# Decoder layer on one core: gate masks as fused instructions on VectorE, all sixteen low parts of the expert chunks on GpSimd

**Profile.** One profiled execution on the slowest core, in us unless ns is written; L12 is line 12 of the kernel. 1 busy time (PEld: TensorE's weight loads), 2 busy tenths in 40 slices (PEclk: granted clock), 3 DMA queues, 4 the chain that ended last, 5 costly groups with the idle time before them and its releaser, 6 DMA issues.

```text
span 823.2 us, 16883 instructions
## 1 busy us (share of the span) xinstructions
PE 707.0 (86%) x5442; PEld 494.7 (60%) x5442; DVE 642.1 (78%) x1602; ACT 378.4 (46%) x716; POOL 561.8 (68%) x566
## 2 busy tenths in 40 slices
PE   2563898989898998989899998989999898989792
PEld 1242575757575675757576675757576575757571
DVE  5649678887879787887879788887978888787772
ACT  1240444455454544455454455455454455445452
POOL 8126677877778696777768597777778697763452
PEclk9999799999999998999999899999899999999996
DMA  3854342324243422324243333324342332302000
GB/s 106 227 169 152 119 156 80 142 82 171 91 163 110 150 90 93 140 78 172 90 162 108 111 108 106 145 71 162 107 162 84 109 134 84 124 14 105 14 14 13
DMA packets 57657, 92.97 MB, mean 113 GB/s; under 512 B 5392, under 2 KB 45200, under 8 KB 55568
## 3 DMA queue, kind: packets, MB, share of 16 engines
q1 hardware_dynamic: 57616, 92.45, 33.7%
HBM read 74.86 MB, written 17.04 MB: 112 GB/s over the span
## 4 chain that ended last, share of the span: by engine, by line
POOL 26%; PE 25%; issue 21%; DVE 21%; ACT 3%; DMA 2%; POOLq 1%; DVEq 1%; SPq 0%; ACTq 0%
POOL hid_l L436 8%; POOL picked L408 7%; POOL picked L410 5%; DVE hid L754 5%; DVE smax L686 4%; PE ps_moe L852 3%; PE ps_hid L841 3%; PE ps_moe L853 3%; PE ps_moe L855 3%; DVE hid_l L734 2%; POOL x2b L459 2%; PE ps_hid L843 2%; PE ps_hid L842 2%; POOL picked L420 2%; PE ps_score L895 2%
## 5 line engine op out<-in xcount | busy, mean ns | idle before, releaser
L542 ACT ACTIVATE hid_h<-hid 128x512 fp32r<-128x512 f32 x256 | 159.9, 630 | 235.8 <-DVE hid L754 234.9
L754 DVE SCALAR_TENSOR_TENSOR hid<-ps_hid,gates 128x512 f32<-128x512 f32 x256 | 175.6, 686 | 67.1 <-POOL hid_l L436 37.5
L436 POOL TENSOR_TENSOR hid_l<-hid,hid_h 128x512 fp32r<-128x512 f32 x128 | 164.0, 1281 | 91.1 <-ACT hid_h L542 51.5
L841 PE MATMUL ps_hid<-x1h,win_h 128*128 128x512 f32 x256 | 112.9, 441 | 15.1 <-DVE hid L754 10.6
L852 PE MATMUL ps_moe<-hid_h,wout_h 128*128 128x512 f32 x256 | 121.9, 476 | 0.0
L408 POOL TENSOR_SCALAR picked<-ge 128x256 f32<-128x256 int32 x128 | 109.5, 855 | 7.6 <-DMA ge<-in_gate_e 2.2
L855 PE MATMUL ps_moe<-hid_l,wout_h 128*128 128x512 f32 x256 | 105.8, 413 | 2.4 <-POOL hid_l L436 2.0
L410 POOL TENSOR_TENSOR picked<-picked,gw 128x256 f32<-128x256 f32 x128 | 99.8, 780 | 10.7
L853 PE MATMUL ps_moe<-hid_h,wout_l 128*128 128x512 f32 x256 | 105.4, 412 | 0.0
L734 DVE TENSOR_TENSOR hid_l<-hid,hid_h 128x512 fp32r<-128x512 f32 x128 | 95.9, 749 | 9.5 <-ACT hid_h L542 8.1
L842 PE MATMUL ps_hid<-x1h,win_l 128*128 128x512 f32 x256 | 101.9, 398 | 0.0
(11 more groups left out here) (94 smaller groups left out, 1040.7 us busy)
## 6 DMA issues: line engine op xcount, KB each, us to landing
gates<-gate_dram SPq DMA_DIRECT2D x16, 2048.0 KB, 7.2
k_stack<-k_dram SPq DMA_DIRECT2D x16, 384.0 KB, 3.5
k_heads<-k_dram SPq DMA_DIRECT2D x64, 96.0 KB
q_stack<-q_dram SPq DMA_DIRECT2D x16, 384.0 KB, 3.6
q_heads<-q_dram SPq DMA_DIRECT2D x64, 96.0 KB
xt<-in_x_t SPq DMA_DIRECT2D x16, 256.0 KB, 3.0
k_dram<-k_parts SPq DMA_DIRECT2D x16, 256.0 KB, 2.0
q_dram<-q_parts SPq DMA_DIRECT2D x16, 256.0 KB, 2.0
```

Source lines behind the costliest of these rows:

```text
L436: nc.gpsimd.tensor_tensor(hid_l[:, c % HB, :], hid[:, c % HB, :], hid_h[:, c % HP, :].bitcast(F32), ALU.subtract).then_inc(low_odd, 1)
L542: nc.scalar.activation(hid_h[:, c % HP, :], hid[:, c % HB, :], ACT.Copy).then_inc(high_done, 1)
L754: nc.vector.scalar_tensor_tensor(out=hid[:, c % HB, :], in0=ps_hid[c % 2][:], scalar=0.0, in1=gates[:, s.eu, c // 2, :], op0=ALU.max, op1= ...
L841: nc.tensor.matmul(ps_hid[c % 2][:], win_h[:, w], x1h[:, s.eu, :], start=True, stop=False)
```

**Timings so far.**

| | before |
|---|---|
| time, median of 3 runs | 826.13 us (824.54 to 827.72) |
| the profiled execution: its own time, its span | 825.02 us, 823.2 us |
| busy: TensorE, VectorE, ScalarE, GpSimd | 707.0, 642.1, 378.4, 561.8 us |
| chain that ended last, by engine | GpSimd 26%, TensorE 25%, issue 21%, VectorE 21% |
| mean granted TensorE clock | 0.961 |
| reciprocal roots `ln_rs` on GpSimd (L404) | 48, mean 1.28 us |
| tree of sums `picked` on GpSimd (L420) | 80, mean 1.10 us, the first and largest of each block 2.79 us |
| VectorE busy from 456 to 749 us | 238.0 of 293 us |

**Computes.**

```python
x = layernorm(x + attention(x))                       # 16 heads of 8, a bias that depends on the key's position
h = relu(einsum('edi,bsi->bsed', proj_in, x))         # 8 experts, 256 hidden units each
o = einsum('eid,bsed->bsei', proj_out, h)
onehot = one_hot(ensembles, 8)                        # 64 expert numbers for each token
gate = einsum('bks,bkse->bse', weights, onehot)       # sum of the 64 weights by expert
x = layernorm(x + einsum('bsei,bse->bsi', o, gate))
x = layernorm(x + ffn(x))                             # one of 8 matrices, chosen at run time
```

**Modification.** The mask and its product become one `scalar_tensor_tensor` for each expert on VectorE. All sixteen low parts go to GpSimd, those of chunks 1, 3, 5, 7, 9, 11 and 13 at the head of the next slot, the others at the end of their own. The slots of the picks are 0, 2, 4, 5, 6, 7 and 9; those of the tree stay at 8, 11, 12 and 14. One semaphore counts all low parts.

```diff
-PICK_SLOTS = {1: (0, 1), 2: (2,), 4: (3, 4), 6: (5, 6), 8: (7,)}
+PICK_SLOTS = {0: (0,), 2: (1,), 4: (2,), 5: (3, 4), 6: (5,), 7: (6,), 9: (7,)}
 TREE_SLOTS = {8: (0,), 11: (1,), 12: (2, 3), 14: (4,)}
-LOW_LAST = (5,)
-POOL_FIRST = (1, 3, 11, 13)
+POOL_FIRST = (1, 3, 5, 7, 9, 11, 13)
 # GpSimd
-            def pick_expert(s, e):
-                nc.gpsimd.tensor_scalar(picked[:, e, :, :], ge[:, s.pu, :, :], float(e), None, ALU.is_equal).then_inc(eq_done, 1)
-                pool.wait_ge(eq_done, E * s.pb + e + 1)
-                nc.gpsimd.tensor_tensor(picked[:, e, :, :], picked[:, e, :, :], gw[:, s.pu, :, :], ALU.mult).then_inc(picked_done, 1)
...
                 for c in range(SLOTS):
-                    if s.experts and c % 2 == 0 and c > 0 and c - 1 in POOL_FIRST:
+                    if s.experts and c > 0 and c - 1 in POOL_FIRST:
                         low_part(s, c - 1)
...
                     if s.project:
-                        for e in PICK_SLOTS.get(c, ()):
-                            pick_expert(s, e)
                         for n in TREE_SLOTS.get(c, ()):
                             sum_gates(s, n)
...
-                    if s.experts and c % 2 == 1 and c not in POOL_FIRST:
+                    if s.experts and c not in POOL_FIRST:
                         low_part(s, c)
 # VectorE
+            def pick_expert(s, e):
+                if e == 0:
+                    if due(s.pb):
+                        dve.wait_ge(gate_done, s.pb)
+                    dve.wait_ge(ld_gate[s.pu], 32 * s.ph + 32)
+                nc.vector.scalar_tensor_tensor(out=picked[:, e, :, :], in0=ge[:, s.pu, :, :], scalar=float(e),
+                                               in1=gw[:, s.pu, :, :], op0=ALU.is_equal, op1=ALU.mult).then_inc(picked_done, 1)
...
-            def low_part(s, c):
-                dve.wait_ge(high_done, NC * s.eb + c + 1)
...
-                nc.vector.tensor_tensor(hid_l[:, c % HB, :], hid[:, c % HB, :],
-                                        hid_h[:, c % HP, :].bitcast(F32), ALU.subtract).then_inc(low_even, 1)
...
-                        if due(NC // 2 * s.eb + c // 2):
-                            dve.wait_ge(low_odd if c % 2 else low_even, NC // 2 * s.eb + c // 2)
+                        if due(NC * s.eb + c + 1 - HB):
+                            dve.wait_ge(low_done, NC * s.eb + c + 1 - HB)
                         nc.vector.scalar_tensor_tensor(out=hid[:, c % HB, :], in0=ps_hid[c % 2][:], scalar=0.0,
...
-                    if s.experts and c % 2 == 1 and c not in LOW_LAST:
-                        low_part(s, c - 1)
...
+                    if s.project:
+                        for e in PICK_SLOTS.get(c, ()):
+                            pick_expert(s, e)
```

More of the change, by code:

```diff
@@ L243, in decoder_layer @@
         xb_done = sem("xb_done")
-        eq_done = sem("eq_done")
         picked_done = sem("picked_done")
@@ L259, in decoder_layer @@
         high_done = sem("high_done")
-        low_even, low_odd = sem("low_even"), sem("low_odd")
+        low_done = sem("low_done")
         moe_done, pe_moet = sem("moe_done"), sem("pe_moet")
@@ L436, in low_part @@
                 nc.gpsimd.tensor_tensor(hid_l[:, c % HB, :], hid[:, c % HB, :], hid_h[:, c % HP, :].bitcast(F32),
-                                        ALU.subtract).then_inc(low_odd, 1)
+                                        ALU.subtract).then_inc(low_done, 1)
             def step(s):
[L440 to L443, removed]
                 if s.attend:
@@ L727, in shift @@
                                                op0=ALU.mult, op1=ALU.mult).then_inc(ln_shifted[n], 1)
-            def low_part(s, c):
-                dve.wait_ge(high_done, NC * s.eb + c + 1)
-                if due(NC * s.eb + c + 1 - HB):
-                    dve.wait_ge(pe_moe, NC * s.eb + c + 1 - HB)
-                nc.vector.tensor_tensor(hid_l[:, c % HB, :], hid[:, c % HB, :],
-                                        hid_h[:, c % HP, :].bitcast(F32), ALU.subtract).then_inc(low_even, 1)
             def step(s):
@@ L815, in step @@
                                                 ALU.subtract).then_inc(x1l_done, 1)
-                    if s.experts and c % 2 == 1 and c in LOW_LAST:
-                        low_part(s, c - 1)
             pipeline(dve, step, need_rest, setup)
@@ L853, in expert_out @@
                 nc.tensor.matmul(ps_moe[:], wout_l[:, w], hid_h[:, c % HP, :], start=False, stop=False)
-                pe.wait_ge(low_odd if c % 2 else low_even, NC // 2 * b + c // 2 + 1)
+                pe.wait_ge(low_done, NC * b + c + 1)
                 nc.tensor.matmul(ps_moe[:], wout_h[:, w], hid_l[:, c % HB, :], start=False,
```

**Estimate beforehand.** No engine alone was taken to bound the middle; instruction order on VectorE and GpSimd and when `hid` may start did. Gains up to 4.8 us against waits of 5.3 left steps about level, the ends added 2 to 4: 828 us, range 812 to 845.

**After the run.** The edit cost 2.6% of the run time.

| | before | changed |
|---|---|---|
| time, median | 825.99 us (4 runs) | 847.45 us (4 runs, 846.77 to 848.90) |
| ratio, 95% interval | | 1.0261 (1.0237 to 1.0285), 21.5 us more |
| the profiled execution: its own time, its span | 825.02 us, 823.2 us | 847.46 us, 845.7 us |
| waits of `hid` for a low part made on GpSimd | 37.5 us | 86.3 us |

The lines of the changed kernel's page. The low parts (L428) and `hid` (L741) answer to the earlier trace rows; the fused picks (L699) stand in the place of L408 and L410 there.

What follows compares the result with a forecast made beforehand.

Steps and rivals of the forecast that it cites:

- slower as the likeliest side: Whole kernel: slower by over 0.5% at chance 0.43, against faster 0.34 and within 0.5% 0.23.
- The two new waits: `hid` 10 waits for low part 8 behind the first sum, 3.2 us; `hid` 14 for low part 12, some 1.7 us.
- up to 4.8 us a step: Each step: about 2.5 us less VectorE work, plus 2.3 us of `hid` waits for odd low parts behind picks.
- new waits of 5.3: Each step: 3.2 us before `hid` 10, some 1.7 us before `hid` 14 and 0.4 us for chunk 4.
- the steps come out about level: Middle steps: gain up to 4.8 us against waits of 5.3 us, level within half a microsecond.
- 2.5 us of the gain: VectorE in each of 16 steps: about 2.5 us lighter, from ending some 30 to 50 us lighter in all.
- the sum first (3.2 us): `hid` 9 to `hid` 10: low part 8 behind the tree's first sum, about 5.9 us where it was 2.7.
- the root second (1.7 us): Slot 12: low part behind the reciprocal root, which needs statistics made after `hid` 13; some 1.7 us more before `hid` 14.
- Chunk 4: One of the new waits in each step, put at 0.4 us.
- The two ends: Start: picks added to a loaded VectorE; end: even low parts 1.28 instead of 0.75 us; 2 to 4 us more.
- The other side: Stall behind the sum mostly absorbed: 1 us or more gained each step, 811 us; faster by over 0.5% had 0.34.

**Why the prediction was wrong.**

The prediction said 828 us, 812 to 845, with slower as the likeliest side; the kernel took 847.45 us, 2.6% slower and 2.5 us outside the range. The side was right and the loss far too small.

**The main cause.** On GpSimd, the low part of chunk 12 stands behind the reciprocal root of the first layer norm. The root waits for statistics that VectorE makes after `hid` 13, so the low part, whose input was ready, came 1.8 us too late for `hid` 14 in each step. With these two instructions swapped and nothing else changed, the kernel took 819.70 us, 27.8 us less than the changed kernel and 0.9% less than the kernel before. That is more than the whole loss of 21.5 us.

**What moved, right.** The low parts took 1.29 us on GpSimd (forecast 1.28), the picks 0.50 us on VectorE (0.35 to 0.5), and VectorE ended 50 us lighter (30 to 50). GpSimd ended 61 us lighter, more than forecast, as its 48 reciprocal roots also took 12 us less in all and the sums of its tree 5 us less. The two new waits were named at their slots, and each was there: `hid` 9 to `hid` 10 took 5.3 us (forecast 5.9, before 2.7; the first sum took 2.4 us and not 2.8), and `hid` 13 to `hid` 14 took 1.3 us more than before (1.7).

**The step that failed: a gain of "up to 4.8 us a step" set against new waits of 5.3, so that "the steps come out about level".** The gain was mis-sized. The kernel in which low part 8 stands ahead of the first sum and low part 12 ahead of the root on GpSimd has the gain without the two waits: its step took 44.87 us where it had been 46.40 before. That is a gain of 1.53 us, where the prediction had 4.8 less 0.4 for chunk 4. The changed kernel's step took 47.93 us, so the two waits together cost 3.06 us a step, where it had 4.9. Both terms were too large, the gain by 2.9 us and the waits by 1.8. What was lost is the difference, 1.53 us a step or 23 us over 15 steps, where half a microsecond was allowed for. 2.5 us of the gain was the work that VectorE lost, counted as time. VectorE did lose 50 us of work, but its idle time in front of `hid` rose by 50 us: it reached the next wait earlier. By `hid` 9, ahead of both new waits, the changed kernel had gained 1.0 us a step. A kernel with the picks on VectorE and the low parts left alone confirms it from the other side: VectorE busier by 30 us, time lower by 1.1%. What bounds the step once both waits are gone was not tried; in the chain of work that ended last, TensorE's share rose from 25% before to 44% in the changed kernel and 53% with both low parts ahead.

**The weights of the two waits were wrong too.** The prediction put the sum first (3.2 us) and the root second (1.7 us). Curing the first alone, by making low part 8 before the first sum or the last pick in slot 7 instead of 9, gave 845.06 and 844.70 us, 2 to 3 us back. With the root cured as well, 805.07 us. The first wait is followed by work that has other inputs to wait for: 1.2 of the 2.1 us saved came back before `hid` 14, and 0.5 behind it, where the granted clock was lower (0.68 instead of 0.79). With the root cured as well only the 1.2 us came back.

**The clock was no term of the prediction, and part of the root's wait is paid through it.** The stretch from `hid` 14 to the next `hid` 0 took 7.9 us a step in the mean with the root's wait and without it, but not for one reason. Compared at full clock it was some 0.7 us shorter behind the wait (6.6 us against 7.3 us, in the second step and in the fourteenth), with less left for TensorE to do in it (27 matmuls instead of 34). The granted clock was lower there, 0.79 against 0.94 in the mean, 2 of 13 steps at full clock against 9, and that took the 0.7 us back. So of the 1.9 us a step that the swap saves ahead of `hid` 14, an estimated 1.2 us are the wait's own and 0.7 us the lower clock behind it. This split is read from steps of two profiled executions; no run changed the clock alone.

**Chunk 4**, whose low part now stands on GpSimd too, was put at 0.4 us a step; the gaps behind `hid` 4 and `hid` 5 grew by 0.3 and 0.6 us.

**The two ends** of the kernel, ahead of the first `hid` and from the last step on, were put at 2 to 4 us more. The start gained 4.7 us, where a loss was forecast: the picks' 13.1 us a block were gone from GpSimd, and with the picks alone moved the first `hid` came 3.1 us earlier. The last step lost 4.0 us. Together they were near zero.

**The other side**, 811 us "if the stall behind the sum is mostly absorbed", named how that stall behaved: with the root's wait left in, curing it gave only 2 to 3 us. The 811 us did not come, as the root's wait was not absorbed.

**What to carry to other kernels.**

When work moves to an engine with a fixed order, look at each instruction that it lands behind and ask when that one's input comes; what is ready goes first, and an idle row of the receiving engine with ready work behind it is the thing to search for. Less work on an engine that waits is not time; only the waits that end later or earlier are. Two waits in one loop need not be additive, as here (2 to 3 us, 27.8 us, and 42.4 us for both), so an edit that cures one has to be judged with the other cured too. Price a gain in the same way as a loss: by the wait that it ends, and not by the work that it removes. Here a change that lost 2.6% gained 2.7% with two pairs of instructions swapped.

**What the runs showed of the hardware.**

A VectorE instruction with two inputs in SBUF can last as long as what GpSimd is doing, however small it is. The shift over 4 columns took 0.16 us at the least and 1.26 us at the most in the changed kernel with low part 8 put ahead of the first sum. Here it ran from 449.62 to 450.71 us, and GpSimd's low part from 449.41 to 450.68:

```profile
449.62 1.09 DVE L723 SCALAR_TENSOR_TENSOR ln_shift<-ln_mv,ln_rs 128x4 f32<-128x4 f32 x1
449.41 1.27 POOL L428 TENSOR_TENSOR hid_l<-hid,hid_h 128x512 fp32r<-128x512 f32 x1
```

All 48 shifts of that kernel agree: the 33 that took over 0.2 us each ended 0.02 us behind a GpSimd instruction, and the 15 of 0.16 or 0.17 us had none beside them. The picks show the same: median 0.42 us, longest 1.55 us in the changed kernel. The Trainium skill, GPSIMD Engine Reference, Specifications, says that GpSimd shares its SBUF interfaces with VectorE and contends with VectorE instructions that have two SBUF inputs; these rows agree.

In the middle steps the granted TensorE clock falls in one stretch alone, from `hid` 14 on. Its mean there was 0.68 to 0.83 in the four kernels where TensorE was busy 80 to 91% of the time from `hid` 12 to 14, 0.94 to 0.97 in the two kernels where it was busy 98 to 99%, and 0.94 also in the one with 91% and no wait for low part 12, so this busy share alone does not tell which. The stretch takes longer at the lower clock: in the kernel before it took 7.1 to 7.5 us in the 5 steps at 1.00, 8.1 to 8.5 us in the 5 at 0.79 or 0.80, and 8.9 us in the 3 at 0.61 or 0.62. Such a mean mixes the two levels, 2.4 and 1.2 GHz. In one step of the kernel before it was 0.62, as the clock was at 0.50, the lower level, in the whole window from 452.30 to 459.00 us (columns: the window, its length, busy time of PE, PEld, DVE, ACT and POOL, granted clock, DMA share, GB/s):

```profile
451.37:460.30 8.93, 8.29 (x34) 5.23 (x35) 6.05 (x11) 4.09 (x8) 5.70 (x8) 0.62 0.07 28
```
